# Another merged order of the repeated slot's three streams in layer-0 attention

**Profiler page.** How to read it: one execution, slowest core, us unless ns; L and a number is a source line. 1 busy time by engine, 2 the same in 40 slices (tenths; PEclk the granted TensorE clock), 3 DMA queues, 4 the chain that set the end, 5 groups by cost and what they waited for, 6 DMA issues and landing times.

```text
span 1485.1 us, 26497 instructions
## 1 busy us (share of the span) xinstructions
PE 1315.8 (89%) x8834; PEld 996.1 (67%) x8834; DVE 1088.3 (73%) x3372; ACT 758.6 (51%) x1647; POOL 343.0 (23%) x456
## 2 busy tenths in 40 slices
PE   4489999999999999889967786999999999999556
PEld 2367777777767776656645574788888888887445
DVE  5988898989888897553268565788877788777336
ACT  4226455554646455443324453666666666666233
POOL 4501111120101101000042643322222222222720
PEclk9589999999999999999988888999999999999779
DMA  2000000000000000100003202001121112100101
GB/s 98 1 1 1 1 1 1 1 1 1 2 1 1 1 1 1 44 1 0 0 1 86 69 10 78 2 8 51 58 58 58 58 58 58 58 8 8 42 16 30
DMA packets 39555, 36.21 MB, mean 24 GB/s; under 512 B 2305, under 2 KB 38145, under 8 KB 39169
## 3 DMA queue, kind: packets, MB, share of 16 engines
q1 hardware_dynamic: 37376, 30.36, 6.8%
q0 software_dynamic: 2048, 4.20, 0.9%
HBM read 26.17 MB, written 8.39 MB: 23 GB/s over the span
## 4 chain that ended last, share of the span: by engine, by line
PE 49%; DVE 6%; another core or an unknown queue 4%; issue 2%; ACT 1%; POOL 1%; DVEq 0%; ACTq 0%; POOLq 0%
PE PS L2238 9%; PE PS L2224 8%; PE PS L2165 5%; PE PS L2216 5%; PE PS L2217 4%; PE PS L2251 4%; PE PS L2258 3%; PE PS L2295 2%; PE PS L2185 2%; PE PS L1861 2%; PE PS L2266 2%; PE PS L2305 1%; PE PS L2066 1%; PE PS L2083 1%
## 5 line engine op out<-in xcount | busy, mean ns | idle before, releaser
L1084 ACT ACTIVATE pe_<-PS 128x512 f32<-128x512 f32 (+3 forms) x384 | 175.8, 488 | 152.8 <-PE PS L2066 151.4
L2224 PE MATMUL PS<-ident,PN 128*128 128x128 f32 x1152 | 182.4, 281 | 63.5 <-DVE X L1826 27.3
L1774 DVE CUSTOM_DVE_ANT_0 PS<-PS,mask_row 128x128 f32<-128x128 f32 (+7 forms) x256 | 194.0, 764 | 57.1 <-PE PS L2217 44.5
L1152 ACT ACTIVATE PN<-PS,NM 128x128 f32<-128x128 f32 (+7 forms) x256 | 189.0, 739 | 74.0 <-DVE NM L1774 41.9
L2224 PEld LDWEIGHTS PS<-ident,PN 128*128 128x128 f32 x1152 | 138.7, 144 | 105.6 <-issue 84.2
L2216 PE MATMUL PS<-KA,QA 128*128 128x512 f32 (+3 forms) x384 | 159.5, 416 | 11.6 <-ACT PN L1152 5.7
L2046 PE MATMUL PS<-kta,qta 128*128 128x512 f32 (+3 forms) x384 | 147.1, 416 | 11.2 <-DVE tmqs L1474 6.9
L2066 PE MATMUL PS<-qtb,kta 128*128 128x512 f32 (+3 forms) x384 | 136.2, 385 | 1.0 <-ACT pe_ L1084 0.9
L877 POOL TENSOR_SCALAR_AFFINE_SELECT pe_<-pe_ 128x512 f32<-128x512 f32 x64 | 40.6, 634 | 407.3 <-ACT pe_ L1084 407.3
L2217 PE MATMUL PS<-KB,QA 128*128 128x512 f32 (+3 forms) x384 | 130.7, 353 | 0.0
L967 POOL CAST KA<-RAW 64x512 fp32r<-64x512 f32 x64 | 39.1, 611 | 392.3 <-DVE RAW L1796 366.1
(11 more groups left out here) (298 smaller groups left out, 2920.1 us busy)
## 6 DMA issues: line engine op xcount, KB each, us to landing
W<-w SPq DMA_DIRECT2D x40, 384.0 KB, 4.1
W<-by_expert SPq DMA_DIRECT2D x10, 256.0 KB, 4.7
expert_out<-YS SPq DMA_DIRECT2D x10, 256.0 KB, 2.3
W<-w SPq DMA_DIRECT2D x1, 2508.0 KB, 10.8
by_expert<-WOZ SPq DMA_DIRECT2D x2, 1024.0 KB, 6.8
W<-w SPq DMA_DIRECT2D x1, 1536.0 KB, 6.0
X<-x SPq DMA_DIRECT2D x2, 512.0 KB, 4.8
out<-X SPq DMA_DIRECT2D x2, 512.0 KB, 3.2
```

Source lines behind the costliest of these rows:

```text
L1084: act.activation(pe_[:, h, n % 2, 0:w], PS[:, 4 + h % 2, 0:w], ACT.Exp, scale=HD0 ** -0.5)\
L1152: act.activation(prob_rows(u, r), scores_of(u), ACT.Exp, bias=NM[:, u:u + 1], scale=-1.0, accum_out=SM[:, r % 2, u:u + 1]).then_inc(score_ ...
L1774: dve.tensor_tensor_reduce(scores_of(u), scores_of(u), mask_row[:, S - w:S], -HD1 ** -0.5, -MASKED, ALU.add, ALU.min, NM[:, u:u + 1]).then ...
L2224: ins = pe.transpose(PS[:, ring_bank[item, r], (j - 4 * k) * P:(j - 4 * k + 1) * P], prob_rows(u, r)[:, j * P:(j + 1) * P], ident[:, :])
```

**Starting point.**

| what | value |
|---|---|
| time, median of 3 runs | 1487.48 us (1486.67 to 1488.04) |
| the profiled execution: time, span | 1486.87 us, 1485.1 us |
| mean granted TensorE clock, of full speed | 0.949 |
| PE (TensorE matmul) busy | 1315.8 us, 89% |
| PEld (TensorE weight load) busy | 996.1 us, 67% |
| DVE (VectorE) busy | 1088.3 us, 73% |
| ACT (ScalarE) busy | 758.6 us, 51% |
| the 7 repeated slots lie at about | 105 to 574 us of the span |

**Task.**

```python
# branch 1: the scan over tokens, k and v from xn @ W_KV
def step(params, kvt):
    k_t, v_t = kvt
    g = jax.grad(loss_fn)(params, k_t, v_t)      # loss of silu(k@W1+b1)@W2+b2 against v
    return tuple(p - LR * gp for p, gp in zip(params, g)), None
params, _ = jax.lax.scan(step, (W1, b1, W2, b2), (k, v))
# branch 2: attention, 16 heads of 8
scores = jnp.einsum('bhqd,bhkd->bhqk', q, k) * HD ** (-0.5)
scores = jnp.where(causal[None, None], scores, -jnp.inf)
attn = jax.nn.softmax(scores, axis=-1)
ao = jnp.einsum('bhqk,bhkd->bhqd', attn, v).transpose(0, 2, 1, 3).reshape(B, T, C) @ wo.T
```

**Patch.** The string of letters of `SLOT` is replaced. Each list keeps its own order and its number of steps (46 `t`, 70 `f`, 62 `s`); only how the three are laced together is different. The orders of the head and the tail slot stay.

```diff
-        SLOT = merge(("stsftssffstsffftststsfffstffsftfffffsftfstfsstsftfstfstsffsstfstfstfttsfstssftffftffffftff"
-                 "tstsssfftssssstffstfstfststfsftsfstfsfstfstfsfstfftsfsstsstfsftffttfsftssfftsssfftfsftsf"), t=train(1) + train(0), f=FIRST0, s=SECOND0)
+        SLOT = merge(("stsftssfffffsstttffstfssfstsffftffffsftftfsstssftfsstftssftfstfftsfsttfsstsfstffffftfffts"
+                 "ftftsssftfsssfstfstfstsffststfsstfstfssftsffstsfstfftsffsstssfsftfssfsstffttfstfffttfstfs"), t=train(1) + train(0), f=FIRST0, s=SECOND0)
```

**Predicted.** The prediction took TensorE's in-order queue to set the pace, with only waits movable. Its terms, 0.6 + 0.4 - 0.8 = +0.2 us a slot, +1.4 us over seven, counted as nothing distinguishable from zero: 1488 us, range 1480 to 1496.

**Outcome.** Faster: a run takes 0.57% less time than it did.

The kernel got faster. After the change it takes 1479.09 us in the median of 7 runs (1474.21 to 1479.79), before it 1486.67 us in the median of 7 runs (1481.72 to 1489.13). The ratio is 0.9943 with a 95% interval of 0.9923 to 0.9962, which is 8.5 us less (5.6 to 11.4).

What follows compares the result with a forecast made beforehand.

Steps and rivals of the forecast that it cites:

- TensorE's in-order queue sets the pace; the change can only move waits.: Repeated slots: TensorE counts as busy 65.3 of 67 us; no work added or removed, only waits move, in seven of nine slots.
- Two places get worse: Adjacent y, ds and dc steps (0.6 us a slot), and one first-chunk zc-to-y gap losing two fillers (0.4 us).
- the first y, ds and dc become adjacent: First chunk, sweep 0: losing the st between each pair costs 0.2 us more for ds and 0.2 for dc.
- The last ds and dc adjacent, +0.2 us.: Second chunk: its last ds and dc follow each other directly, costing another 0.2 us a slot.
- One y with two fillers less, +0.4 us; two with more, -0.4 us each.: First-chunk zc-to-y gap loses 0.4 us; y of sweep 0 (first chunk) and sweep 1 (second) gain 0.4 us each.
- +0.2 us a slot ... how score and exponential waits fall can't be summed.: Sum per repeated slot, 0.6 + 0.4 - 0.8 = +0.2 us, +1.4 us over seven; called indistinguishable from zero.
- The way to the other side: Repeated slots: better spaced st and a remove a fifth of 44.0 us of waits, 9 us, ending at 1478.5 us; faster 0.30.

**Why the prediction was wrong.**

**The main cause of the measured outcome.** In each of the seven repeated slots TensorE's in-order queue stands still for less time while it does the same 460 matmuls: 9.61 us of stalls before and 8.00 us after, by one count of the gaps between their starts, so that a slot takes 65.29 in place of 66.91 us. That makes 11.4 us over seven slots in the traces, at the upper end of the 8.5 us (5.6 to 11.4) of the measured ratio. It isn't one stall. The new order of the first 102 letters alone shortens the slot by 0.95 us (ratio 0.9965), that of the last 76 letters alone by 0.71 us (ratio 0.9958), that of the last 34 alone by 0.59 us (ratio 0.9967). Both parts are needed for the 1.62 us, and they add up to within 0.04 us. (Of the steps named below, `zc`, `y`, `ds` and `dc` are the products of a sweep of the scan, `a` and `st` the score pieces of the two passes, and `tq2` is the turn of the queries, which waits for VectorE's last maximum. A filler is a step of another stream between two steps of the scan.)

**"TensorE's in-order queue sets the pace; the change can only move waits."** That only waits moved is so: the instructions are the same in number, and the granted clock in the slots is 1.00 before and after. That TensorE alone sets the pace isn't shown. It stands still for a seventh of the slot, mostly for a result of VectorE or ScalarE, which in turn wait for its products. The rival that VectorE, busy for 58 to 59 us of the slot, paces it by itself doesn't hold: with the new first 55 letters alone the slot was 0.52 us shorter, and the stall ahead of the turn that waits for VectorE's last maximum was 0.77 us, as before. The Trainium skill says (TensorE: Matmul & The Clock Gate, section The mechanism) that matmuls start and end in program order. The traces agree for the starts: all 460 of a slot start in the order of the string, and so a step that isn't ready holds ready ones behind it.

**"Two places get worse": the first y, ds and dc become adjacent, +0.4 us a slot.** This step failed. With that edit alone the slot stayed at 66.91 us and the ratio was 0.9999 (0.9986 to 1.0013). The `ds` step waits for the first error product of VectorE (line 1385), which stands in VectorE's queue behind the scan's convergence check (lines 1429 and 1435). In the kernel after:

```profile
240.74 0.48 DVE L1376 SCALAR_TENSOR_TENSOR sl<-th,zb 128x128 f32<-128x128 f32 x2
241.14 0.42 DVE L1429 TENSOR_TENSOR grc<-grc 128x256 f32<-128x256 f32 x1
...
241.59 0.69 DVE L1435 TENSOR_REDUCE cmax<-grc 128x4 f32<-128x512 f32 x1
...
242.38 0.29 DVE L1385 SCALAR_TENSOR_TENSOR grc<-PS,vb 128x128 f32<-128x128 f32 x1
...
242.73 0.30 PEld L1861 LDWEIGHTS PS<-grc 128*128 128x128 f32 x2 [0.59 <-DVE grc L1385]
```

The error product can't begin before 242.38 us, however early `y` is issued, and the check ahead of it lasts 1.1 us. The slot begins at 238.32 us here, so that `ds` starts 4.41 us into it. Before, the slot began at 241.45 us and `ds` started at 245.86 us, 4.41 us into it as well. The filler taken out from between `y` and `ds` was put ahead of `y`, and `y` starts 0.18 us later for it (3.41 in place of 3.23 us). Here a filler was worth as much ahead of the pair as within it, since VectorE was at work on the check all the while. `dc` did wait by 0.18 us more, as the prediction had it, and the next `zc` waited by 0.19 us less.

**The last ds and dc adjacent, +0.2 us.** The `dc` step stalls by 0.43 us, twice that. But in the same stretch of the string the stall of 0.77 us ahead of the second `tq2` turn is gone, which the prediction hadn't listed.

**One y with two fillers less, +0.4 us; two with more, -0.4 us each.** The first was about right: a `y` step of the first chunk (sweep 3) stalls by 0.32 in place of 0.00 us. The two gains were over-priced. The one in the first chunk had no stall to lose before (0.00 us), and the one in the second chunk fell from 0.23 to 0.10 us. So the two gave 0.13 us in place of 0.8 us. The 0.4 us was the mean of the weight-load waits for `sl`; it can't stand for a given place, since a part of such a wait lies under the matmul before, and the stalls of the `y` steps before differ from 0 to 0.4 us.

**"+0.2 us a slot ... how score and exponential waits fall can't be summed."** Here lies the rest of the miss, -1.62 in place of +0.2 us a slot. The sum was made of a few scan steps alone, and all other waits were put at nothing. Of the stalls before, 0.77 us were ahead of the second `tq2` turn, 1.73 us ahead of `a` steps and 0.88 us ahead of `st` steps, in all a third of 9.61 us, and the new order takes 1.36 us of that. The sum also left out `ds` steps further on: in the second chunk that of sweep 0 stalls by 0.05 in place of 0.49 us, and that of sweep 3 by 0.11 in place of 0.31 us. The wait of the turn was no hidden one. It was the longest row in the waits of the matmul side of the kernel before, 5.4 us in 8 waits, seven of them in repeated slots, and that the new string has `ds` and `dc` behind the turn and the last score pieces further ahead could be read from the letters. The way to the other side that the prediction named (scores better spaced, a fifth of the 44.0 us of weight-load waits gone, 1478.5 us) lies near the measured 1479.09 us, but by luck in part. The waits that it named fell by 16.4 us and not by 9 us, nearly all of it waits for exponentials (18.6 to 2.2 us), while the stall ahead of the `st` steps, which have these waits, fell by 0.12 us a slot, 0.8 us in all. What gave the time were `ds` (0.79 us a slot), the `tq2` turn (0.77 us) and the `a` steps (0.47 us), less what `dc` and `y` cost. The forecast of 1488 us and its lower end of 1480 us were too high. The sum itself, 1.4 us more than the 1487.48 us of before, would have been 1488.9 us.

**What to carry to other kernels.**

When several streams are laced into one in-order queue, list the stalls of that queue by place, from the gaps between the starts of its instructions, and compare both orders at the places where they have done the same work. A mean wait tells nothing of one place, and a filler ahead of a pair can be as good as one between it. Look first at the waits in which the matmul side itself is idle, and at every stream; but don't book a stall as gain when it is removed, since here 0.71 us of one gave 0.23 us when it was taken away alone. And look at the engines that aren't in the argument: a lead of 0.73 us shrank by 0.26 us in those slots in which a VectorE operation met a copy of GpSimd.

**What the runs showed of the hardware.**

A wait of the weight load costs TensorE more than its own length. Two scan pairs of 128-column matmuls of the kernel before (start, us, line, operation); the weight load of the first had waited 0.24 us, that of the second not at all:

```profile
247.60 0.49 PE L1861 MATMUL PS<-g,grc 128*128 128x128 f32 x2
247.93 0.39 PE L1861 MATMUL PS<-grc,g 128*128 128x128 f32 x2
```

The pair behind the wait takes 0.49 us in place of 0.39, as its second matmul starts 0.10 us late. In the `zc`, `y`, `ds` and `dc` steps of the repeated slots this late second matmul stands behind 117 of 126 weight loads that had waited for VectorE in the kernel before, and behind all 91 in the kernel after; of those without such a wait 28 of 140 and 28 of 175 have it. So a place that no longer waits can give back about 0.1 us more than the wait itself showed.

VectorE's `sl` operations of 128x128 elements take 0.28 to 0.33 us as a rule. In the traces of the eight kernels 48 took 0.48 us or so and 7 took 0.57 us, and every one of these 55 ran while GpSimd was at a copy; of the 878 that met no GpSimd instruction none was slow. One in the head slot took 2.4 us, beside a GpSimd instruction of the same length. Other `sl` operations met one and weren't slowed, and in some places the copy took longer in place of `sl` (0.52 for 0.40 us). With the new first 102 letters this makes one and the same order run in slots of two lengths, 65.86 and 66.13 us.

A matmul of 512 columns in `a` or `st` is followed by the next after 0.232 us where nothing holds it. Apart from such places the starts of the steps repeat from slot to slot to some hundredths of a us. Whole executions of one kernel differ by up to 8 us (1481.28 to 1489.38 us for the kernel before). In the kept traces the part ahead of the repeated slots differs by 1.2 us between kernels and the part behind them by 9 us, so most of the spread seems to lie behind the slots; no second trace of one kernel shows it.
